# Six images end by accumulating copies and ten by VectorE's additions, in alternating order

## The chip, the cores and the metric

The kernel runs on one core of a Trainium2 chip. The metric is the time on the device in microseconds (us), the median of three runs. The span is the time from the first to the last instruction of one profiled execution.

## The reference

`x` is 16 images of 256 x 256. Each goes through three stages, each image by itself except where a recurrence runs over something else:

```python
h = tok_ref(x)                                   # three levels of a Haar transform, weighted bands, back
h = h + attn_ref(layernorm(h), Wq, Wk, Wv, Wo)   # causal attention, 16 heads
h = h + ffn_ref(layernorm(h), ...)
# ffn_ref, xt running over the 16 images:
def step(c, xt):
    ft = sigmoid(xt @ wf.T + c @ uf.T + bf)
    it = sigmoid(xt @ wi.T + c @ ui.T + bi)
    gt = tanh(xt @ wc.T + c @ uc.T + bc)
    return ft * c + it * gt
h = tanh(x @ wo.T + c_final @ uo.T + bo)
```

What matters here is the last line. `c_final` is known only when the recurrence has gone over all 16 images, and only then can the tanh of any image be taken. So for every image there remain, at the very end, one addition of `c_final @ uo.T + bo` (in the kernel `cu`, one 256 x 256 block for all images), one tanh, and one addition of the image's residual.

## The kernel before

An image is [128 partitions x 512 elements] of float32, `IMG` = 512, 256 KB. The main part runs 18 overlapping slots: in each, one image is prepared and its attention scores are made, one image's attention is finished, and one goes through a step of the recurrence. The order of the work on every engine is written out by hand in lists of names (`PE_ORDER`, `DVE_ORDER` and so on; the last slots have lists of their own, `DVE_LAST`, `ACT_LAST`). The names that the change touches are `CHI` (ScalarE, `split_state_hi`) and `CLO` (VectorE, `split_state_lo`): after each step of the recurrence they split the state `c2` into a high and a low part, `c_hi` and `c_lo`, for the next step's products.

Residuals: the tensor `hidden` has room for 8 images (`RING`). Images 0 to 7 have to make room, so SyncE copies each of their residuals to `out` in DRAM when it is complete (name `SPILL`, line 621, semaphore `spilled`); images 8 to 15 stay in `hidden` until the end. The product with `wo` of each image is kept in `xo`, which has room for all 16. `tok_x` and `tok_t` (4 KB a partition each) belong to the first stage, which is over long before the end.

The end of the program (from line 952 on VectorE):

- TensorE makes `c2 @ uo` once the last state is there, VectorE adds `bo_row` and has `cu` (kept in `xn`), line 952.
- VectorE adds `cu` to the 16 images of `xo` in order, line 961 (`pre_ready`), ScalarE takes the tanh of each, line 804 (`tanh_ready`).
- Images 0 to 7: GpSimd waits for each tanh and issues a copy to `out` that adds to what lies there, line 694 (`accumulated`). So the residual that was copied out early is added by the copy.
- Images 8 to 15: after its 16 additions VectorE adds the residual from `hidden`, line 965 (`summed`), and SyncE issues a plain copy to `out` for each, line 632 (`stored`).
- SyncE waits for all 16 copies, and the program ends.

SyncE's list ends with `MT.16`, the copy of the last image's row maxima, `max_rows`, to `q_stack` (line 604), for which TensorE's scores of that image wait.

Of the kernel before, what the change touches and what calls it, by code (L numbers as in the profile page):

```python
# [22 lines left out]
ALU = mybir.AluOpType  # L23
# [4 lines left out]
IMAGES = 16  # L28
# [4 lines left out]
TILES = S // P  # L33
KT = D // P
IMG = TILES * D
# [19 lines left out]
TOK_STEPS = TOK_FWD + TOK_SCALE + TOK_INV  # L55
# [8 lines left out]
SPLIT = WQ, WK, WV, WF, WI, WC, WX, UF, UI, UC = range(10)  # L64
WHOLE = WO, UX = range(2)
RING = 8

S1_BANKS = 12
S1_RING = 2
# [84 lines left out]
SLOTS = IMAGES + 2  # L154
# [83 lines left out]
def build(nc, x, weights, tok_w, tok_b, col_b, bo, halves, out):  # L238
    ctx = ExitStack()
    with ctx:  # L240
# [6 lines left out]
        def sem(name):  # L247
            return ctx.enter_context(nc.semaphore(name))


        hidden = sb("hidden", [P, RING * IMG])
# [115 lines left out]
        c_ready = sem("c_ready")  # L367
        cu_ready = sem("cu_ready")
        pre_ready, tanh_ready, summed = sem("pre_ready"), sem("tanh_ready"), sem("summed")
        stored, accumulated = sem("stored"), sem("accumulated")  # L370

        block = ctx.enter_context(nc.Block())
# [180 lines left out]
        def move_hidden(sp, first_image, of_pair=range(2), tiles=range(TILES)):  # L553

            blocks = P // BR
            for i in of_pair:
                for tile in tiles:
                    off = (first_image % RING + i) * IMG + tile * D
                    for ch in range(2):
# [2 lines left out]
                                     tok_x[first:first + 2 * blocks - 1:2, :].rearrange("b (r c) -> b r c", c=BC))\  # L562
                          .then_inc(hidden_in[i], 16)

        HIDDEN_DMAS = TILES * 2 * 16

        def stack_part(eng, slot, done, parts, stack, blocks, part):
# [6 lines left out]
        def rows_of(image):  # L574
            return out[bass.ds(image, 1)].rearrange("o (i p) c -> p (o i) c", p=P)

        @block.sync
        def _(sp):
# [48 lines left out]
                    move_hidden(sp, slot.at(lambda t: t + 1))  # L627


            for k in range(RING, IMAGES):  # L630
                sp.wait_ge(summed, k - RING + 1)
                sp.dma_start(rows_of(k), xo[:, k * IMG:(k + 1) * IMG].rearrange("p (i c) -> p i c", i=TILES))\
                  .then_inc(stored, 16)
            sp.wait_ge(stored, 16 * (IMAGES - RING))
            sp.wait_ge(accumulated, 16 * RING)


        @block.gpsimd
        def _(pool):
# [49 lines left out]


            pool.wait_ge(spilled, 16 * RING)
            for k in range(RING):
                pool.wait_ge(tanh_ready, k + 1)
                pool.dma_start(rows_of(k), xo[:, k * IMG:(k + 1) * IMG].rearrange("p (i c) -> p i c", i=TILES),
                               accum_op=ALU.add).then_inc(accumulated, 16)

# [2 lines left out]
        def _(act):  # L699
# [16 lines left out]
            for name, n, slot in steps("ACT"):  # L716
# [53 lines left out]
                elif name == "X" and slot.back:  # L770
                    full(act, slot, "X")
                    act.copy(xo[:, bass.ds(slot.at(lambda t: (t - 2) * IMG), IMG)], bank("X"))\
                       .then_inc(stage_emptied[JOB_BANK["X"]], 1)
                elif name == "MT" and slot.middle:
                    wait(act, mt_full, slot, lambda t: t)
                    wait(act, max_stacked, slot, lambda t: 16 * (t - 1))
                    act.copy(max_rows[:, :], mt_rows[:, 0:S]).then_inc(mt_emptied, 1)
                elif name == "EXP3" and slot.has("SUM"):
                    tok_exps(act, slot)
                elif name == "HALF" and slot.middle:  # L780


                    wait(act, pv_done, slot, lambda t: PV_GROUPS * (t - 1) + 2 * n + 2)
                    wait(act, attn_ready, slot, lambda t: 2 * (t - 1))
                    wait(act, sum_ready, slot, lambda t: 3 * (t - 1) + n)
                    act.activation(first_v[:, :], pv[:, 0], ACT.Copy, scale=low16)
                    act.activation(second_sum[:, n], pv[:, 1], ACT.Copy, scale=low8[n]).then_inc(parts_ready, 1)
                elif name == "LN1" and slot.next_front:
                    ln_apply(act, slot, 0)
                elif name == "CHI" and slot.back:  # L790
                    split_state_hi(slot)
                elif name == "E" and slot.middle:
                    if n % 3 == 0:

                        wait(act, pv_done, slot, lambda t: PV_GROUPS * (t - 1) + n // 3 - 1)
                    wait(act, s2_full, slot, lambda t: S2_BANKS * (t - 1) + n + 1)
                    act.activation(probs[:, n % PROB_RING, :], s2[:, n % 2, :], ACT.Exp, scale=SCALE)\  # L797
                       .then_inc(probs_ready, 1)


            for k in range(IMAGES):
                at = slice(k * IMG, (k + 1) * IMG)
                act.wait_ge(pre_ready, k + 1)
                act.activation(xo[:, at], xo[:, at], ACT.Tanh).then_inc(tanh_ready, 1)


# [1 line left out]
        def _(dve):  # L808
# [42 lines left out]
            for name, n, slot in steps("DVE"):  # L851
# [20 lines left out]
                elif name == "C" and slot.back:  # L872
# [6 lines left out]
                    else:  # L879
# [4 lines left out]
                        wait(dve, c_half, slot, lambda t: t)  # L884
                        dve.scalar_tensor_tensor(out=c, in0=f, scalar=0.5, in1=i, op0=ALU.mult, op1=ALU.add)\
                           .then_inc(c_ready, 1)
                elif name == "CLO" and slot.back:
                    split_state_lo(slot)
                elif name in ("XT1", "XT2") and slot.has(name):
                    which = int(name[2]) - 1  # L890
# [65 lines left out]
            flat_cu = cu[:, :, :].rearrange("p i c -> p (i c)")  # L956

            dve.wait_ge(stage_emptied[JOB_BANK["X"]], job_number(JOB_BANK["X"]))
            for k in range(IMAGES):
                at = slice(k * IMG, (k + 1) * IMG)  # L960
                dve.tensor_tensor(xo[:, at], xo[:, at], flat_cu, ALU.add).then_inc(pre_ready, 1)  # L961
            for k in range(RING, IMAGES):
                at = slice(k * IMG, (k + 1) * IMG)
                dve.wait_ge(tanh_ready, k + 1)
                dve.tensor_tensor(xo[:, at], xo[:, at], hidden[:, (k - RING) * IMG:(k - RING + 1) * IMG], ALU.add)\
                   .then_inc(summed, 1)


        @block.tensor
# [249 lines left out]
```

## Time and profile before

| what | us |
|---|---|
| median of three runs (576.6 to 577.77) | 577.67 |
| the profiled execution | 577.38 |
| its span | 575.6 |
| the end: from VectorE's first addition of `cu` to the end of the span | 23.1 |

The page's first part gives busy time by engine, with its share of the span. The timeline gives instructions in order of time, neighbours of one kind merged, with start and length; the length of a merged row runs from the first start to the last end. A table of stretches gives, for each stretch of time, what each engine was busy in it, the mean share of the 16 DMA engines, and the rate of all copies together. That share can exceed 1, since an engine works at several packets at once.

### The profile page before, as it was taken

What the parts mean: (1) busy time and instruction counts of PE and PEld (TensorE: products, weight loads), DVE (VectorE), ACT (ScalarE), POOL (GpSimd) and SP (SyncE); (2) the same over time, 40 slices, a digit from 0 to 9 for tenths busy, and PEclk for the clock granted to TensorE, in tenths of its full rate; (3) what the DMA queues carried; (4) which work ended last, traced back from release to release, by engine and by line L of the source; (5) the groups of instructions that cost most, each with busy time, mean ns of one, the idle gap of its engine ahead of it and who ended that gap; (6) DMA issues with size and microseconds to landing.
All of it is one profiled execution on the core that took longest, in us unless ns stands there. A gap on an engine that the chain in (4) does not pass through costs nothing.

```text
span 575.6 us, 12419 instructions
## 1 busy us (share of the span) xinstructions
PE 483.1 (84%) x4472; PEld 401.5 (70%) x4472; DVE 435.6 (76%) x1581; ACT 314.3 (55%) x660; POOL 290.5 (50%) x486
## 2 busy tenths in 40 slices
PE   0068787999899999999999999999999998998820
PEld 0056556778787878788778778787878786777820
DVE  6757689777988798878887878879887768765284
ACT  0432376475747566665647465657475655563361
POOL 7355578855475636573666448454752320341042
PEclk9997699999999999999999989999999999999875
DMA  6542412070406150434125130614050404000039
GB/s 251 193 112 74 109 47 70 15 188 2 132 3 144 60 129 3 115 89 99 33 67 138 45 86 1 149 38 112 1 141 10 112 2 111 3 1 2 0 48 244
DMA packets 46445, 45.76 MB, mean 79 GB/s; under 512 B 5296, under 2 KB 44848, under 8 KB 46128
## 3 DMA queue, kind: packets, MB, share of 16 engines
q1 hardware_dynamic: 36720, 36.32, 23.2%
q10 hardware_dynamic: 7488, 6.56, 4.6%
q0 software_dynamic: 2176, 2.10, 2.6%
q8 instruction: 35, 0.57, 0.4%
q14 instruction: 26, 0.21, 0.1%
HBM read 9.04 MB, written 6.29 MB: 27 GB/s over the span
## 4 chain that ended last, share of the span: by engine, by line
PE 57%; DVE 19%; ACT 6%; issue 5%; POOL 5%; DMA 3%; SPq 3%; DVEq 0%; ACTq 0%
PE stage L997 35%; PE s L1097 6%; PE pv L1142 6%; PE s L1123 4%; PE s L1094 3%; SPq L571 3%; PE stage L991 2%; DVE row_max L912 2%; POOL ln L532 2%; ACT xn L545 2%; DVE xo L961 2%; DVE hidden L866 1%; DMA q_stack<-q_parts 1%; DVE row_sum L938 1%; DVE neg_max_parts L857 1%
## 5 line engine op out<-in xcount | busy, mean ns | idle before, releaser
L683 POOL TENSOR_SCALAR_AFFINE_SELECT probs<-probs 128x256 f32<-128x256 f32 (+1 forms) x192 | 100.1, 530 | 138.1 <-ACT probs L797 135.3
L797 ACT ACTIVATE probs<-s 128x512 f32<-128x512 f32 x192 | 107.6, 599 | 24.4 <-PE s L1123 22.6
L912 DVE TENSOR_REDUCE row_max<-s 128x2 f32<-128x512 f32 x128 | 83.9, 685 | 36.6 <-PE s L1097 36.5
L997 PE MATMUL stage<-xt_hi,w_hi 128*128 128x256 f32 x320 | 99.3, 310 | 5.3 <-DVE c_lo L846 2.2
L997 PE MATMUL stage<-xt_hi,w_lo 128*128 128x256 f32 x320 | 92.4, 289 | 0.0
L997 PE MATMUL stage<-xt_lo,w_hi 128*128 128x256 f32 x320 | 92.2, 288 | 0.0
L767 ACT ACTIVATE gate<-stage,gate_b 128x256 f32<-128x256 f32 x96 | 40.3, 471 | 80.2 <-PE stage L997 80.2
L1097 PE MATMUL s<-k_stack,q_stack 96*128 96x256 bf16 (+1 forms) x512 | 75.1, 254 | 7.6 <-DMA q_stack<-q_parts 3.0
L920 DVE CUSTOM_DVE_ANT_0 s<-s,mask_qk 128x128 f32<-128x128 f32 x256 | 65.7, 321 | 7.4 <-issue 7.4
L997 PEld LDWEIGHTS stage<-xt_hi,w_hi 128*128 128x128 f32 x320 | 63.5, 198 | 10.0 <-issue 6.7
L1123 PE MATMUL s<-q_stack,k_stack 98*128 98x256 bf16 (+1 forms) x512 | 66.4, 251 | 2.9 <-ACT probs L797 1.5
L997 PEld LDWEIGHTS stage<-xt_hi,w_lo 128*128 128x128 f32 x320 | 63.5, 198 | 0.3
L997 PEld LDWEIGHTS stage<-xt_lo,w_hi 128*128 128x128 f32 x320 | 63.2, 197 | 0.0
L1142 PE MATMUL pv<-probs,v_pad 128*32 128x256 f32 (+1 forms) x1024 | 55.3, 334 | 2.8 <-POOL probs L683 2.8
L1097 PEld LDWEIGHTS s<-k_stack,q_stack 96*128 96x128 bf16 x512 | 43.3, 101 | 18.6 <-DMA q_stack<-q_parts 8.5
L997 PE MATMUL stage<-c_hi,w_hi 128*128 128x256 f32 x192 | 54.6, 284 | 0.0
L997 PE MATMUL stage<-c_hi,w_lo 128*128 128x256 f32 x192 | 54.5, 284 | 0.0
L997 PE MATMUL stage<-c_lo,w_hi 128*128 128x256 f32 x192 | 54.4, 283 | 0.0
L1123 PEld LDWEIGHTS s<-q_stack,k_stack 98*128 98x128 bf16 x512 | 37.9, 100 | 14.8 <-ACT probs L797 4.2
L545 ACT ACTIVATE xn<-hidden,ln 128x256 f32<-128x256 f32 x64 | 34.9, 595 | 17.9 <-DVE ln L537 17.7
L1142 PEld LDWEIGHTS pv<-probs,v_pad 128*32 128x32 f32 x1024 | 27.2, 109 | 25.0 <-issue 8.0
L997 PE MATMUL stage<-w_hi,xt_hi 128*128 128x256 f32 x128 | 39.6, 309 | 0.1
(129 smaller groups left out, 1159.5 us busy)
## 6 DMA issues: line engine op xcount, KB each, us to landing
q_stack<-q_parts SPq DMA_DIRECT2D x96, 128.0 KB, 3.2
k_stack<-k_parts SPq DMA_DIRECT2D x48, 128.0 KB, 3.1
k_stack<-k_parts ACTq DMA_DIRECT2D x48, 128.0 KB, 3.2
tok_x<-x_in SPq DMA_DIRECT2D x8, 512.0 KB, 3.2
hidden<-tok_x SPq DMA_DIRECT2D x60, 64.0 KB, 2.1
out<-hidden SPq DMA_DIRECT2D x8, 256.0 KB, 2.8
out<-xo POOLq DMA_DIRECT2D x8, 256.0 KB, 7.7
out<-xo SPq DMA_DIRECT2D x8, 256.0 KB, 5.0
```

The lines of the kernel that those rows point to most:

```text
L545: last = eng.activation(xn[:, i, :], src[:, i, :], ACT.Identity, scale=ln[:, 1, i:i + 1], bias=ln[:, 2, i:i + 1])
L571: eng.dma_start(stack[b:QK_ROWS:len(blocks), slot.par].rearrange("r h t -> r (h t)"), parts[:, part].rearrange("p m t -> p (m t)")).then_i ...
L683: pool.affine_select(out=own_keys, in_=own_keys, compare_op=ALU.is_ge, fill=0.0, base=0, pattern=[[0, heads], [1, P]], channel_multiplier= ...
L767: last = act.activation(gate[:, g, m, :], bank(name)[:, m * S:(m + 1) * S], ACT.Tanh, scale=0.5 if name in "FI" else 1.0, bias=gate_b[:, g ...
L797: act.activation(probs[:, n % PROB_RING, :], s2[:, n % 2, :], ACT.Exp, scale=SCALE)\
L912: dve.tensor_reduce(row_max[:, 1, 2 * n - 8:2 * n - 6], s1[:, n % S1_RING, :].rearrange("p (h k) -> p h k", h=2), AX_X, ALU.max)\
L920: last = dve.tensor_tensor_reduce(at, at, mask_qk[:, :], 1.0, LOWEST, ALU.add, ALU.max, row_max[:, 0, 4 * n + m:4 * n + m + 1])
L997: last = pe.matmul(dst, lhs, rhs, start=(clear and n == 0), stop=(n == len(terms) - 1), skip_group_check=not clear)
L1094: pe.matmul(by_head[:, :, P:S], ident_b[:, :], mask_qk[:, :].unsqueeze(1).to_broadcast([P, 2, P]), start=True, stop=False, skip_group_chec ...
L1097: last = pe.matmul(by_head[:, m, :], q_stack[0:QK_ROWS, slot.par, h, i * P:(i + 1) * P], k_stack[0:QK_ROWS, slot.par, h, 0:keys], start=(i ...
L1123: last = pe.matmul(by_head[:, m, :], k_stack[0:S2_ROWS, par, place(h), i * P:(i + 1) * P], q_stack[0:S2_ROWS, par, place(h), S - queries:S ...
L1142: last = pe.matmul(pv[32 * j:32 * (j + 1), which, S - queries:S], lhs, probs[:, b, m * queries:(m + 1) * queries], start=(which == 0 and i ...
```

## The change

- `LAST_ORDER` sets the order in which VectorE and ScalarE go through the images at the end: images 0 to 5, which still end by accumulating copies, take turns with images 8 to 12; then 13, 14, 15, 6 and 7.
- Images 6 and 7 end like 8 to 15, by VectorE's addition and a plain store. Their residuals are read back from `out` into `tok_t` by two plain copies (`reloaded`), issued by SyncE after its list and once all of the first stage's steps and all spills are done.
- VectorE no longer adds `cu` to all images first: from the third addition on, each is followed by the residual's addition of the image two places back, where that one has it.
- The splits of the state after the last step, which nothing reads, are left out.

The whole diff, but for blank lines and the declaration of the semaphore `reloaded`:

```diff
@@ -64,6 +64,9 @@
 SPLIT = WQ, WK, WV, WF, WI, WC, WX, UF, UI, UC = range(10)
 WHOLE = WO, UX = range(2)
 RING = 8
+ACCUMULATED = 6
+LAST_ORDER = (0, 8, 1, 9, 2, 10, 3, 11, 4, 12, 5, 13, 14, 15, 6, 7)
+ADDED_ORDER = [image for image in LAST_ORDER if image >= ACCUMULATED]
 S1_BANKS = 12
 S1_RING = 2
@@ -367,6 +370,7 @@
         c_ready = sem("c_ready")
         cu_ready = sem("cu_ready")
         pre_ready, tanh_ready, summed = sem("pre_ready"), sem("tanh_ready"), sem("summed")
         block = ctx.enter_context(nc.Block())
@@ -562,6 +566,12 @@
                                      tok_x[first:first + 2 * blocks - 1:2, :].rearrange("b (r c) -> b r c", c=BC))\
                           .then_inc(hidden_in[i], 16)
+        def kept(image):
+            if image < RING:
+                return tok_t[:, (image - ACCUMULATED) * IMG:(image - ACCUMULATED + 1) * IMG]
+            return hidden[:, (image - RING) * IMG:(image - RING + 1) * IMG]
         HIDDEN_DMAS = TILES * 2 * 16
         def stack_part(eng, slot, done, parts, stack, blocks, part):
@@ -627,12 +637,17 @@
                     move_hidden(sp, slot.at(lambda t: t + 1))
-            for k in range(RING, IMAGES):
-                sp.wait_ge(summed, k - RING + 1)
+            sp.wait_ge(tok_step, TOK_STEPS * IMAGES // 2)
+            sp.wait_ge(spilled, 16 * RING)
+            for k in range(ACCUMULATED, RING):
+                sp.dma_start(kept(k).rearrange("p (i c) -> p i c", i=TILES), rows_of(k)).then_inc(reloaded, 16)
+            for n, k in enumerate(ADDED_ORDER):
+                sp.wait_ge(summed, n + 1)
                 sp.dma_start(rows_of(k), xo[:, k * IMG:(k + 1) * IMG].rearrange("p (i c) -> p i c", i=TILES))\
                   .then_inc(stored, 16)
-            sp.wait_ge(stored, 16 * (IMAGES - RING))
-            sp.wait_ge(accumulated, 16 * RING)
+            sp.wait_ge(stored, 16 * (IMAGES - ACCUMULATED))
+            sp.wait_ge(accumulated, 16 * ACCUMULATED)
         @block.gpsimd
@@ -689,8 +704,8 @@
             pool.wait_ge(spilled, 16 * RING)
-            for k in range(RING):
-                pool.wait_ge(tanh_ready, k + 1)
+            for k in range(ACCUMULATED):
+                pool.wait_ge(tanh_ready, LAST_ORDER.index(k) + 1)
                 pool.dma_start(rows_of(k), xo[:, k * IMG:(k + 1) * IMG].rearrange("p (i c) -> p i c", i=TILES),
                                accum_op=ALU.add).then_inc(accumulated, 16)
@@ -787,7 +802,7 @@
                     act.activation(second_sum[:, n], pv[:, 1], ACT.Copy, scale=low8[n]).then_inc(parts_ready, 1)
                 elif name == "LN1" and slot.next_front:
                     ln_apply(act, slot, 0)
-                elif name == "CHI" and slot.back:
+                elif name == "CHI" and slot.back and slot.t + 1 < SLOTS:
                     split_state_hi(slot)
                 elif name == "E" and slot.middle:
                     if n % 3 == 0:
@@ -798,9 +813,9 @@
                        .then_inc(probs_ready, 1)
-            for k in range(IMAGES):
+            for n, k in enumerate(LAST_ORDER):
                 at = slice(k * IMG, (k + 1) * IMG)
-                act.wait_ge(pre_ready, k + 1)
+                act.wait_ge(pre_ready, n + 1)
                 act.activation(xo[:, at], xo[:, at], ACT.Tanh).then_inc(tanh_ready, 1)
@@ -884,7 +899,7 @@
                         wait(dve, c_half, slot, lambda t: t)
                         dve.scalar_tensor_tensor(out=c, in0=f, scalar=0.5, in1=i, op0=ALU.mult, op1=ALU.add)\
                            .then_inc(c_ready, 1)
-                elif name == "CLO" and slot.back:
+                elif name == "CLO" and slot.back and slot.t + 1 < SLOTS:
                     split_state_lo(slot)
                 elif name in ("XT1", "XT2") and slot.has(name):
                     which = int(name[2]) - 1
@@ -956,14 +971,22 @@
             flat_cu = cu[:, :, :].rearrange("p i c -> p (i c)")
             dve.wait_ge(stage_emptied[JOB_BANK["X"]], job_number(JOB_BANK["X"]))
-            for k in range(IMAGES):
+            dve.wait_ge(reloaded, 16 * (RING - ACCUMULATED))
+            def add_kept(n):
+                k = LAST_ORDER[n]
+                at = slice(k * IMG, (k + 1) * IMG)
+                if k >= ACCUMULATED:
+                    dve.wait_ge(tanh_ready, n + 1)
+                    dve.tensor_tensor(xo[:, at], xo[:, at], kept(k), ALU.add).then_inc(summed, 1)
+            for n, k in enumerate(LAST_ORDER):
                 at = slice(k * IMG, (k + 1) * IMG)
                 dve.tensor_tensor(xo[:, at], xo[:, at], flat_cu, ALU.add).then_inc(pre_ready, 1)
-            for k in range(RING, IMAGES):
-                at = slice(k * IMG, (k + 1) * IMG)
-                dve.wait_ge(tanh_ready, k + 1)
-                dve.tensor_tensor(xo[:, at], xo[:, at], hidden[:, (k - RING) * IMG:(k - RING + 1) * IMG], ALU.add)\
-                   .then_inc(summed, 1)
+                if n >= 2:
+                    add_kept(n - 2)
+            add_kept(IMAGES - 2)
+            add_kept(IMAGES - 1)
         @block.tensor
```

How it stands on the engines, first VectorE at the end of the program. `xo<-xo,xn` adds `cu` to an image, `xo<-xo,hidden` and `xo<-xo,tok_t` add a residual. Before:

```order
L878 SCALAR_TENSOR_TENSOR gate<-gate,c 128x512 [waits stage_emptied1]
L882 SCALAR_TENSOR_TENSOR gate<-gate 128x512 [waits stage_emptied0,stage_emptied2]
L885 SCALAR_TENSOR_TENSOR c<-gate 128x512 [waits c_half]
L846 SCALAR_TENSOR_TENSOR c_lo<-c,c_hi 128x512 [waits c_hi_ready]
L952 TENSOR_TENSOR xn<-stage,bo_row 128x512 [waits stage_full1]
L961 TENSOR_TENSOR xo<-xo,xn 128x512 [waits stage_emptied2,stage_emptied1,cu_ready]
L961 TENSOR_TENSOR xo<-xo,xn 128x512 x15
L965 TENSOR_TENSOR xo<-xo,hidden 128x512 [waits tanh_ready] x8
```

VectorE at the same place now; the rows left out go on in pairs of `cu` additions with one residual between:

```order
L900 SCALAR_TENSOR_TENSOR c<-gate 128x512 [waits c_half]
L967 TENSOR_TENSOR xn<-stage,bo_row 128x512 [waits stage_full1]
L985 TENSOR_TENSOR xo<-xo,xn 128x512 [waits stage_emptied2,reloaded,stage_emptied1,cu_ready]
L985 TENSOR_TENSOR xo<-xo,xn 128x512 x3
L981 TENSOR_TENSOR xo<-xo,hidden 128x512 [waits tanh_ready]
L985 TENSOR_TENSOR xo<-xo,xn 128x512 x2
L981 TENSOR_TENSOR xo<-xo,hidden 128x512 [waits tanh_ready]
...
L985 TENSOR_TENSOR xo<-xo,xn 128x512
L981 TENSOR_TENSOR xo<-xo,hidden 128x512 [waits tanh_ready]
L981 TENSOR_TENSOR xo<-xo,tok_t 128x512 [waits tanh_ready] x2
```

The `c_lo` split is gone, the residual's additions have moved in between the additions of `cu`, and there are ten of them.

Next SyncE's queue from its last copies of `q_parts` on, before:

```order
L571 DMA q_stack<-q_parts 16x8x512 [waits q2_ready]
L571 DMA q_stack<-q_parts 16x8x512
L604 DMA q_stack<-max_rows 2x16x256 [waits mt_emptied]
L571 DMA q_stack<-q_parts 16x8x512 [waits stage_emptied1]
L604 DMA q_stack<-max_rows 2x16x256 [waits mt_emptied]
L632 DMA out<-xo 128x2x256 [waits summed] x8
L240 UNCONDITIONAL_BRANCH [waits accumulated,stored]
```

SyncE's queue at the same place now:

```order
L581 DMA q_stack<-q_parts 16x8x512 [waits q2_ready]
L581 DMA q_stack<-q_parts 16x8x512
L614 DMA q_stack<-max_rows 2x16x256 [waits mt_emptied]
L581 DMA q_stack<-q_parts 16x8x512 [waits stage_emptied1]
L614 DMA q_stack<-max_rows 2x16x256 [waits mt_emptied]
L643 DMA tok_t<-out 128x2x256 [waits spilled,tok_step]
L643 DMA tok_t<-out 128x2x256
L647 DMA out<-xo 128x2x256 [waits summed] x10
L243 UNCONDITIONAL_BRANCH [waits accumulated,stored]
```

The two reads have come in behind the last copy of `max_rows`, and there are ten stores instead of eight. GpSimd's last rows are the same but for the count: six accumulating copies instead of eight.

## Rows read from the trace of the kernel before

**Rows 1.** The page: span, busy time by engine, one line of the DMA issues.
```profile
span 575.6 us, 12419 instructions
PE 483.1 (84%) x4472; PEld 401.5 (70%) x4472; DVE 435.6 (76%) x1581; ACT 314.3 (55%) x660; POOL 290.5 (50%) x486
...
tok_x<-x_in SPq DMA_DIRECT2D x8, 512.0 KB, 3.2
```

**Rows 2.** Timeline of all engines, 549 to 576: start us, length us, engine, line.
```profile
549.67 0.63 ACT L712 ACTIVATE c_hi<-c 128x512 fp32r<-128x512 f32 x1 [1.55 <-DVE c L885]
...
549.78 1.97 PE L997 MATMUL stage<-w_all,c 128*128 128x256 f32 x8 [1.11 <-DVE c L885]
550.20 0.57 ACT L772 COPY xo<-stage 128x512 f32<-128x512 f32 x1
550.33 0.69 DVE L846 SCALAR_TENSOR_TENSOR c_lo<-c,c_hi 128x512 fp32r<-128x512 f32 x1 [0.69 <-ACT c_hi L712]
551.78 0.69 DVE L952 TENSOR_TENSOR xn<-stage,bo_row 128x512 f32<-128x512 f32 x1 [0.76 <-PE stage L997]
552.51 9.72 DVE L961 TENSOR_TENSOR xo<-xo,xn 128x512 f32<-128x512 f32 x16
553.23 9.66 ACT L804 ACTIVATE xo<-xo 128x512 f32<-128x512 f32 x16 [2.46 <-DVE xo L961]
554.53 10.02 POOL L694 DMA_DIRECT2D out<-xo  x8 [22.76 <-ACT xo L804]
562.15 4.89 DVE L965 TENSOR_TENSOR xo<-xo,hidden 128x512 f32<-128x512 f32 x8
562.86 9.15 SPq L632 DMA_DIRECT2D out<-xo  x8
```

**Rows 3.** Stretches, 556 to 575: busy by engine, PEclk, DMA share, GB/s.
```profile
556.00:557.00 1.00, 0.00 (x0) 0.00 (x0) 1.00 (x3) 1.00 (x3) 1.00 (x3) 0.50 0.64 39
557.00:560.00 3.00, 0.00 (x0) 0.00 (x0) 3.00 (x6) 3.00 (x6) 3.00 (x7) 0.50 1.13 143
560.00:565.00 5.00, 0.00 (x0) 0.00 (x0) 5.00 (x9) 2.89 (x5) 4.54 (x4) 0.50 1.21 179
565.00:570.50 5.50, 0.00 (x0) 0.00 (x0) 2.04 (x4) 0.00 (x0) 0.00 (x0) 0.50 1.18 242
570.50:574.00 3.50, 0.00 (x0) 0.00 (x0) 0.00 (x0) 0.00 (x0) 0.00 (x0) 0.50 1.09 383
574.00:575.00 1.00, 0.00 (x0) 0.00 (x0) 0.00 (x0) 0.00 (x0) 0.00 (x0) 0.50 0.45 158
```

**Rows 4.** Waits of SyncE's queue, 550 to 576: in total, times, longest.
```profile
SPq L240 <- DMA out<-xo: 3.1, 1, 3.1
```

**Rows 5.** DMA queues, 565 to 570.5 (q0 accumulating, q1 plain): packets, MB, share.
```profile
q0 software_dynamic: 766, 0.73, 83.9%
q1 hardware_dynamic: 614, 0.60, 34.4%
```

**Rows 6.** One line each: ns min/median/max, first and last start; landing in us.
```profile
L961 DVE TENSOR_TENSOR xo<-xo,xn x16: 681/683/692, 552.5 to 561.5; 128x512 f32<-128x512 f32 x16
...
L632 SPq DMA_DIRECT2D out<-xo x8: 382/1200/1642, 562.9 to 571.3; - x8
...
DMA to landing us min/median/max: 3.9/5.0/7.5
...
L621 SPq DMA_DIRECT2D out<-hidden x8: 590/592/605, 125.4 to 333.1; - x8
...
DMA to landing us min/median/max: 2.4/2.8/3.5
```

**Rows 7.** Timeline near the place of the reload: SyncE's last list entry, then TensorE.
```profile
502.18 0.66 SPq L604 DMA_DIRECT2D q_stack<-max_rows  x1
...
505.69 0.61 PE L1123 MATMUL s<-q_stack,k_stack 98*128 98x256 bf16 x4
```

**Rows 8.** Stretch 500 to 520, columns as in rows 3.
```profile
500.00:520.00 20.00, 18.49 (x195) 14.41 (x193) 10.38 (x26) 12.49 (x28) 7.48 (x14) 1.00 0.01 3
```

More of the change, by code:

```diff
@@ L369, in build @@
         pre_ready, tanh_ready, summed = sem("pre_ready"), sem("tanh_ready"), sem("summed")
+        reloaded = sem("reloaded")
         stored, accumulated = sem("stored"), sem("accumulated")
```

## The prediction

> **What bounds the kernel now.** The change touches only the end of the program and one idle moment at 503 us, so I read the end. The page gives the span and who is busy [rows 1]. The timeline of all engines gives the order there [rows 2]: TensorE's last product ends near 551.8, VectorE then adds `cu` to 16 images from 552.51, ScalarE follows with 16 tanh from 553.23, GpSimd issues its first accumulating copy at 554.53, VectorE adds eight residuals from 562.15, SyncE issues its first plain store at 562.86. VectorE is done at 562.15 + 4.89 = 567.04, but the span is 575.6. What fills the last 8.6 us is the copying: the table of stretches shows the DMA engines busy without a break from some point after 556 to after 574 [rows 3], and SyncE, after its eighth issue, still waits 3.1 us for `out<-xo` [rows 4]. So the end is set by the sum of the copies' work on the DMA engines, from the first data to the last, and no longer by VectorE.
>
> Two prices come out of the table, with 262.1 KB for an image. From 560 to 565 no plain store has yet moved a byte: 179 GB/s, so **an accumulating image takes 262.1/179 = 1.46 us**. From 570.5 to 574 nothing but plain stores is left: 383 GB/s, so **a plain image takes 0.68 us** [rows 3]. Both kinds share the same engines, and the sharing costs nothing visible: from 565 to 570.5 0.73 MB went accumulating and 0.60 MB plain [rows 5]; 0.73/0.179 + 0.60/0.383 is 4.1 + 1.6 = 5.7 us, done in 5.5.
>
> Where does the copying begin and end? From 556 to 557 it moved 39 KB at a DMA share of 0.64, so I put the first data at 556.6; from 574 to 575 it moved 158 KB, which at 383 GB/s is 0.4 us with a thinning tail, so I put the last at 574.7. That is 18.1 us for 8 accumulating and 8 plain images. Eight plain are 5.4, so the accumulating ones took 12.7, or **1.58 us each on average**; they are dearer than 1.46 because of the first 3 us, at 143 GB/s, 1.83 us each [rows 3].
>
> **The change part by part.**
>
> *Six accumulate, ten are stored.* Two images go from the dear kind to the cheap one. At the average the copies take 6 x 1.58 + 10 x 0.68 = 16.3 us; at the steady price 6 x 1.46 + 6.8 = 15.6. Before: 18.1. The gain is 1.8 to 2.5 us. I take 2.2: the early plain stores come while the accumulating queue was running thin (143 instead of 179), so part of that loss, but not surely all, is filled up. An estimate by the Trainium skill's "DMA: Bandwidth & Descriptors", section "Specifications", stands apart from this: it gives some 358 GB/s as a core's limit at HBM, by which a plain image would take 0.73 us and the ten 0.5 us more than I count. The trace shows 383 over 3.5 us, so the row decides.
>
> *Is there always work for the DMA engines?* This is what the alternating order has to provide. VectorE's pitch is (561.5 - 552.5)/15 = 0.60 us [rows 6]. It now runs 26 additions instead of 24. The first plain image is the fifth addition and done at 552.51 + 4 x 0.60 + 0.68 = 555.6, against 562.8 before; then one every three additions, 1.8 us, until six are out, and four more within 3.6 us. The accumulating images also come every 1.8 us (tanh number 0, 2, 4, 6, 8, 10) instead of every 0.6. A pair of them is 1.46 + 0.68 = 2.1 us of copying per 1.8 us, so once it has begun the queue grows rather than empties. The first accumulating image is issued as before, at 554.53: the start of the copying at 556.6 stays. The second needs the third addition's tanh (553.23 + 2 x 0.60 + 0.63 = 555.1), before GpSimd took it up anyway. I count no idle time.
>
> *VectorE's end.* The last addition starts at 552.51 + 25 x 0.60 and ends at about 568.3, 1.2 us later than now. Each addition of a residual waits for a tanh: the closest are numbers 13 to 15. The last `cu` addition is the 23rd and ends at 566.5, its tanh at 567.1, the residual starts at 567.6: 0.4 us to spare. After 568.3 a store still needs its issue and transfer; eight stores of the same size in the idle middle of the program landed 2.4 to 3.5 us after issue, the eight at the end 3.9 at best [rows 6]. So no earlier than 570.7 to 572.2 for the last landing, against about 572.9 by the copying (556.6 + 16.3; 572.2 at the low price). The copying still decides, but by little: this floor takes the gain away from me if it is the slower of the two.
>
> *Early reload.* Two plain reads, 512 KB, go out on SyncE after its last `max_rows` copy (issued 502.18, 0.66 us), so at 502.9 [rows 7]. They are queued behind it, and nothing else is queued on SyncE. The DMA share from 500 to 520 is 0.01 [rows 8], and they are wanted at 552.5: no cost. GpSimd's queue is not passed by them. If they did delay `max_rows`, the price is at most their own 2 x 0.68 = 1.4 us on TensorE, whose first scores for the last image start at 505.69, 2.8 us after the reload's issue [rows 7]; I put that at zero, since the small copy is ahead of them. The nearest load, 512 KB of `x_in`, lands 3.2 us after its issue [rows 1], so these are in by about 507.
>
> *Last state splits left out.* `c_hi` (0.63 us at 549.67) and `c_lo` (0.69 at 550.33) disappear. VectorE would have been free at 551.0 and waits for TensorE until 551.78 anyway; ScalarE's copy of the last X may come earlier, and the first addition at 552.51 waits for `xn`, not for it [rows 2]. Zero.
>
> **Sum.** 575.6 - 2.2 = 573.4 for the span. The profiled execution took 577.38 with 1.8 outside the span, so 575.2; the median of the three runs is 577.67, 0.3 more. I forecast **575.4 us**. A difference of 0.2% (1.2 us) is about what a measurement of this kernel can tell from none.
>
> **The rivals.**
>
> *A. SyncE's issues become the chain.* At the end they now take 1.20 us at the median, though 0.59 in the middle of the program [rows 6]. If 1.20 is their own price when they follow each other, then the last five stores, ready at 565.9 or sooner to 568.3, go out at 564.7, 565.9, 567.1, 568.3, 569.5, and the last lands 3.9 later, at 573.4: span 573.8, time 575.8. For it: the row. Against: 0.59 to 0.60 when the engines are not crowded, so 1.20 looks like the result of full queues. It is hardly to be told from my forecast by time.
>
> *B. No change: gaps between accumulating copies.* The two windows before 560 may be slow because an image that arrives alone doesn't fill the engines. Now every one arrives 1.8 us after its forerunner. At 1.83 each the sum is 6 x 1.83 + 6.8 = 17.8 us, a gain of 0.3 only; time 577.3. For it: 143 against 179 GB/s. Against: the plain stores are there from about 557.5 to fill.
>
> *C. Slower: mixing is dear.* If a plain image that is interleaved with accumulating ones held the engines as long as they do, six of them would cost 6 x (1.46 - 0.68) = 4.7 us more: 15.6 + 4.7 = 20.3, which is 2.2 more than now; time 579.8. It turns the sign from 0.40 us more per interleaved image (2.4/6). Against: the shared stretch, 5.5 us where the separate prices ask 5.7.
>
> *D. GpSimd is held up.* Its eight issues took 10.02 us with VectorE adding throughout [rows 2], 1.25 each. Now six are needed within 16 us, so even doubled they would fit: 554.5 + 6 x 2.5 = 569.5, then 1.46 and landing, about 572.5. Beside this, the Trainium skill's "SBUF — State Buffer", section "Who interferes with whom", says that a VectorE instruction with two inputs in SBUF gets in the way of a GpSimd instruction that reads SBUF. Longer stretches of such additions would then hold up the copies' preparation; the trace of before has both side by side and still shows 179 GB/s.
>
> **How the numbers follow.** Forecast (span shorter by 1.5 to 3.0): 0.58. A: 0.14. B: 0.15. C: 0.05. D or a delayed score product, losing 1 to 1.4 of the gain: 0.08. Faster by over 0.2% are the forecast, A and half of D and some of B: 0.78; within it 0.16; slower 0.06. The range goes from 574.3, where the early loss is filled in full and the median swings by half a us, to 577.2, which is just short of B.
>
> **What would show it.** Right: a table of stretches with both kinds moving from about 558, near 250 GB/s in the mixture, no stretch with the DMA share well below 1 until the end; last data at 572 to 573; VectorE's last addition near 568.3 with no idle time; SyncE's final wait of some 2 to 3 us. Wrong, for A: SyncE's issues at 1.2 us while the DMA share drops. For B: shares of 0.7 between 558 and 566. For C: under 200 GB/s in the mixture. For the reload: a first score product of the last image later than 505.7, or a reload that lands after 552. Anything that moves the time by over 1 us before 550 us would speak against the whole reading.

## The result and the profile after

The changed kernel took 574.89 us (median of 22 runs), the kernel before 576.90 us in the same rounds. The ratio is 0.9957 with a 95% interval of 0.9940 to 0.9974, so faster by 0.43%; it leaves out the one run that fell in a slower state of the chip (581.06 us), and it is not the quotient of the two medians.

Single runs of either kernel scatter by several us, and this scatter goes with the granted clock of TensorE: in the 22 runs of the changed kernel the span was 570.2 us at a mean granted clock of 0.971 and 576.4 at 0.954. The moment in the profile at which the end begins scatters too: VectorE's first addition of `cu` stands at 549.9 to 554.3 us in the eleven profiles of this study, though nothing ahead of it differs but the reading back of residuals and the two splits of the state. All comparisons below are therefore made on **the end**: from VectorE's first addition of `cu` to the end of the span. The page rounds a span to 0.1 us; in the subtractions here it has the trace's second decimal. Before, the end was 575.65 - 552.51 = 23.1 us [rows 1, 2]; after, 572.31 - 551.39 = 20.9 us, 2.2 less. Each kernel was profiled once. The one pair that shows how steady the end is are the changed kernel and the same with the two splits of the state put back, 20.9 and 20.8 us, though their first additions lie 1.6 us apart; so differences of 0.1 or 0.2 us are not told apart here.

The timeline of the changed kernel, start us, length us, engine, line; it answers to [rows 2]:

```profile
547.83 0.69 DVE L900 SCALAR_TENSOR_TENSOR c<-gate 128x512 f32<-128x512 f32 x1
...
550.67 0.69 DVE L967 TENSOR_TENSOR xn<-stage,bo_row 128x512 f32<-128x512 f32 x1 [2.15 <-PE stage L1020]
551.39 2.50 DVE L985 TENSOR_TENSOR xo<-xo,xn 128x512 f32<-128x512 f32 x4
552.12 2.44 ACT L819 ACTIVATE xo<-xo 128x512 f32<-128x512 f32 x4 [3.94 <-DVE xo L985]
553.41 3.85 POOL L709 DMA_DIRECT2D out<-xo  x3 [22.73 <-ACT xo L819]
553.81 0.68 DVE L981 TENSOR_TENSOR xo<-xo,hidden 128x512 f32<-128x512 f32 x1
...
554.52 14.15 SPq L647 DMA_DIRECT2D out<-xo  x10
...
565.85 1.28 DVE L981 TENSOR_TENSOR xo<-xo,tok_t 128x512 f32<-128x512 f32 x2
```

GpSimd's first copy is issued 2.0 us after the first addition, as before; SyncE's first store comes 3.1 us after it instead of 10.4; VectorE ends at 567.1, 15.7 us after its first addition, without a pause. The stretches of the same profile (last two columns: DMA share, GB/s) answer to [rows 3]:

```profile
555.00:556.00 1.00, 0.00 (x0) 0.00 (x0) 1.00 (x3) 0.87 (x2) 1.00 (x1) 0.50 0.75 82
...
557.00:560.00 3.00, 0.00 (x0) 0.00 (x0) 3.00 (x6) 2.40 (x4) 1.79 (x3) 0.50 1.16 228
560.00:565.00 5.00, 0.00 (x0) 0.00 (x0) 5.00 (x9) 3.10 (x5) 2.06 (x2) 0.50 1.19 251
565.00:568.00 3.00, 0.00 (x0) 0.00 (x0) 2.13 (x4) 0.63 (x1) 0.00 (x0) 0.50 1.19 252
568.00:571.00 3.00, 0.00 (x0) 0.00 (x0) 0.00 (x0) 0.00 (x0) 0.00 (x0) 0.50 1.09 378
571.00:572.00 1.00, 0.00 (x0) 0.00 (x0) 0.00 (x0) 0.00 (x0) 0.00 (x0) 0.50 0.22 76
```

From 557 to 568 both kinds of copies move together at 228 to 252 GB/s, where before it was 143 and then, until the plain stores began to move at about 565, 179. Read as in the prediction, with the same 0.3 us for the thinning tail, the copying lasts from about 555.4 to 571.5, 16.1 us, against 18.1. SyncE's wait at the end is 3.0 us, in the place of [rows 4]:

```profile
SPq L243 <- DMA out<-xo: 3.0, 1, 3.0
```

### The profile page after: what moved, and what is told of

The parts are those of the page before. It is cut to its first block, busy times and chain, and to the rows that moved or that the text cites. A ratio compares the mean times of both kernels' runs of the same rounds, so it can differ in the third digit from the quotient of the medians.

```text
span 572.3 us, 12408 instructions
## 1 busy us (share of the span) xinstructions
PE 480.6 (84%) x4457; PEld 400.7 (70%) x4472; DVE 435.2 (76%) x1582; ACT 314.0 (55%) x659; POOL 288.4 (50%) x484
## 4 chain that ended last, share of the span: by engine, by line
PE 58%; DVE 20%; ACT 6%; issue 5%; POOL 5%; DMA 3%; SPq 2%; ACTq 0%; DVEq 0%
PE stage L1020 36%; PE s L1120 6%; PE pv L1165 6%; PE s L1146 4%; PE s L1117 3%; PE stage L1014 2%; POOL ln L536 2%; DVE row_max L927 2%; ACT xn L549 2%; SPq L581 2%; DVE xo L985 2%; DVE hidden L881 2%; DVE row_sum L953 1%; DMA tok_x<-x_in 1%; DVE bn L523 1%
## 5 line engine op out<-in xcount | busy, mean ns | idle before, releaser
L549 ACT ACTIVATE xn<-hidden,ln 128x256 f32<-128x256 f32 x64 | 34.9, 594 | 18.4 <-DVE ln L541 18.1
```

Of the source, the lines that this page charges most:

```text
L549: last = eng.activation(xn[:, i, :], src[:, i, :], ACT.Identity, scale=ln[:, 1, i:i + 1], bias=ln[:, 2, i:i + 1])
```

## The experiments

Two readings stood against each other: that the end is the sum of all copies' work on the DMA engines, and that it hangs on something else: the order, VectorE's last addition, GpSimd's queue. Each kernel below starts from the changed one. The last column is the moment at which VectorE's last addition is done, counted from its first addition of `cu`. A kernel for which no ratio stands ran only once, for its profile.

| kernel | accumulating + plain | the end, us | time against before, 95% interval | VectorE done after |
|---|---|---|---|---|
| before | 8 + 8 | 23.1 | | 14.5 |
| order alone | 8 + 8 | 22.2 | 0.9986 (0.9965 to 1.0008) | 14.7 |
| count alone | 6 + 10 | 21.7 | 0.9976 (0.9955 to 0.9998) | 15.7 |
| the change | 6 + 10 | 20.9 | 0.9957 (0.9940 to 0.9974) | 15.7 |
| splits put back | 6 + 10 | 20.8 | | 15.7 |
| late reload | 6 + 10 | 22.7 | | 15.7 |
| five, plain image first | 5 + 11 | 20.6 | 0.9959 (0.9936 to 0.9983) | 16.5 |
| five, same start | 5 + 11 | 20.4 | | 16.3 |
| four | 4 + 12 | 19.9 | 0.9941 (0.9915 to 0.9968) | 16.9 |
| copies don't add | 0 + 16 | 18.6 | | 15.7 |
| GpSimd adds | 0 + 16 | 26.0 | 1.0049 (1.0022 to 1.0076) | 23.0 |

The ratios carry the ends. On the 577 us of before they are worth 0.8 us (order), 1.4 (count), 2.5 (the change), 2.4 (five), 3.4 (four) and -2.8 (GpSimd adds); the end before less theirs, taken before rounding, is 0.9, 1.5, 2.2, 2.5, 3.3 and -2.8. So nothing that matters happens ahead of the end. By the times alone, though, only the signs of some are shown: the interval of the order alone takes in 1, that of the count alone ends just below it, and those of the change, five and four overlap.

### The count alone

```diff
-LAST_ORDER = (0, 8, 1, 9, 2, 10, 3, 11, 4, 12, 5, 13, 14, 15, 6, 7)
+LAST_ORDER = (0, 1, 2, 3, 4, 5, 8, 9, 10, 11, 12, 13, 14, 15, 6, 7)
...
-                if n >= 2:
-                    add_kept(n - 2)
-            add_kept(IMAGES - 2)
-            add_kept(IMAGES - 1)
+            for n in range(IMAGES):
+                add_kept(n)
```

> One part alone: six accumulating and ten plain images, residuals 6 and 7 read back, but VectorE adds cu to all 16 images first and the ten residuals after (order 0 to 5, 8 to 15, 6, 7). Measure of the end: from VectorE's first addition of cu to the end of the span, 23.1 us before, 20.9 after. Theory (the sum of the copies' work on the DMA engines sets the end): the slow first 3 us stay, two images of 1.46 become two of 0.68, so 23.1 - 1.6 = 21.5 us. Rival 'order' (the gain comes from the interleaving, the count gives little): about 23. Rival 'VectorE' (the last addition and its store's latency set the end): last addition ends 15.7 us after the first begins, store lands 3.9 later, 0.4 to the end: 20.0.

It took 573.57 - 551.89 = 21.7 us, near the theory's 21.5 and far from both rivals' 23 and 20.0. Its stretches:

```profile
556.00:559.00 3.00, 0.00 (x0) 0.00 (x0) 3.00 (x6) 3.00 (x6) 3.00 (x5) 0.50 1.11 140
559.00:565.00 6.00, 0.00 (x0) 0.00 (x0) 6.00 (x11) 3.28 (x6) 2.45 (x2) 0.50 1.21 179
...
567.00:572.00 5.00, 0.00 (x0) 0.00 (x0) 0.63 (x2) 0.00 (x0) 0.00 (x0) 0.50 1.09 383
```

The thin first 3 us (140 GB/s) and the two rates, 179 and 383, stand as before; there is only less of the slow kind and more of the fast one. SyncE's first store is as late as before, and still 1.5 us are gained: this part of the gain needs no earlier start of the plain stores.

### The order alone

```diff
-ACCUMULATED = 6
-LAST_ORDER = (0, 8, 1, 9, 2, 10, 3, 11, 4, 12, 5, 13, 14, 15, 6, 7)
+ACCUMULATED = 8
+LAST_ORDER = (0, 8, 1, 9, 2, 10, 3, 11, 4, 12, 5, 13, 6, 14, 7, 15)
```

> The other part alone: eight and eight images as before, nothing read back, but in alternating order (0, 8, 1, 9, ...) with the residual's additions between those of cu. Theory (sum of the copies' work): only the thin first 3 us (143 instead of 179 GB/s) are filled: 8 x 1.46 + 8 x 0.68 = 17.1 us of copying instead of 18.1, so the end takes 22.1 us; 23.1 if nothing is filled. Rival 'order': about 21. Rival 'VectorE': last addition ends 14.5 us after the first begins, + 3.9 + 0.4 = 18.8.

It took 574.57 - 552.33 = 22.2 us, against the theory's 22.1. The stretch that had been thin now runs at 228 GB/s with both kinds in it:

```profile
557.00:560.00 3.00, 0.00 (x0) 0.00 (x0) 3.00 (x6) 1.85 (x4) 2.41 (x2) 0.50 1.15 228
560.00:574.00 14.00, 0.00 (x0) 0.00 (x0) 6.95 (x12) 4.60 (x8) 4.78 (x4) 0.50 1.14 245
```

The two parts give 1.5 and 0.9 us, 2.4 together, and the whole change 2.2: within what single profiles can tell they add up, as they should where one reduces the work and the other fills the thin start. What keeps the start thin is not shown here.

### The splits put back

```diff
-                elif name == "CHI" and slot.back and slot.t + 1 < SLOTS:
+                elif name == "CHI" and slot.back:
...
-                elif name == "CLO" and slot.back and slot.t + 1 < SLOTS:
+                elif name == "CLO" and slot.back:
```

> The changed kernel with the last two splits of the state (c_hi, c_lo) put back. Theory: they lie beside TensorE's product with uo, so the end stays 20.9 us from the first addition and the first addition stays 1.4 us behind the end of TensorE's last state product chain as after (c2 ready to first addition 2.9 us). Rival: they hold ScalarE's copy of the last X and with it the first addition, +0.5 us there.

```profile
549.45 0.69 DVE L900 SCALAR_TENSOR_TENSOR c<-gate 128x512 f32<-128x512 f32 x1
...
550.83 0.69 DVE L861 SCALAR_TENSOR_TENSOR c_lo<-c,c_hi 128x512 fp32r<-128x512 f32 x1 [0.69 <-ACT c_hi L727]
552.29 0.69 DVE L967 TENSOR_TENSOR xn<-stage,bo_row 128x512 f32<-128x512 f32 x1 [0.76 <-PE stage L1020]
553.01 1.29 DVE L985 TENSOR_TENSOR xo<-xo,xn 128x512 f32<-128x512 f32 x2
```

From the start of the last `c` to the first addition it is 553.01 - 549.45 = 3.56 us; in the changed kernel it is 551.39 - 547.83, 3.56 as well: the split is gone, and VectorE waits 2.15 us for TensorE instead of 0.76. The price of the splits was nothing, and the end is the same (573.85 - 553.01 = 20.8).

### Copies that don't add

Images 0 to 5 lack their residual in this kernel's output.

```diff
-                pool.dma_start(rows_of(k), xo[:, k * IMG:(k + 1) * IMG].rearrange("p (i c) -> p i c", i=TILES),
-                               accum_op=ALU.add).then_inc(accumulated, 16)
+                pool.dma_start(rows_of(k), xo[:, k * IMG:(k + 1) * IMG].rearrange("p (i c) -> p i c", i=TILES))\
+                    .then_inc(accumulated, 16)
```

> The changed kernel, but the six copies from GpSimd don't add: they store plainly, so images 0 to 5 lack their residual. Everything else, the queue too, is the same. Theory (adding in the copy is the dear part): 16 x 0.68 = 10.9 us of copying, which is then no longer the bound; the end is VectorE's last addition (15.7) + landing 2.8 to 3.9 + 0.4 = 18.9 to 20.0 us. Rival (GpSimd's queue itself is slow, adding or not): 20.9 us as after, with 179 GB/s or so as its rate.

The end took 571.48 - 552.84 = 18.6 us, a little below the expected 18.9 to 20.0, and not the rival's 20.9. GpSimd's queue is not what is slow: the same six copies, adding and not adding (GpSimd's issue in ns, and landing in us, min/median/max). The changed kernel:

```profile
L709 POOL DMA_DIRECT2D out<-xo x6: 1194/1202/1702, 553.4 to 561.5; - x6
...
DMA to landing us min/median/max: 5.0/6.7/7.4
```

The one whose copies don't add:

```profile
L709 POOL DMA_DIRECT2D out<-xo x6: 725/726/925, 554.9 to 562.9; - x6
...
DMA to landing us min/median/max: 2.8/3.3/3.4
```

Now the DMA engines have slack, and its stretch shows it by a share under 1:

```profile
557.00:568.00 11.00, 0.00 (x0) 0.00 (x0) 11.00 (x20) 7.00 (x12) 2.90 (x4) 0.50 0.86 288
```

So this run also measures the other limit by itself: VectorE's last addition, done 15.7 us after the first begins, plus **2.9 us** for the store's issue, its data and the end of the program.

### Four accumulate, twelve are stored

```diff
-ACCUMULATED = 6
-LAST_ORDER = (0, 8, 1, 9, 2, 10, 3, 11, 4, 12, 5, 13, 14, 15, 6, 7)
+ACCUMULATED = 4
+LAST_ORDER = (0, 8, 1, 9, 2, 10, 3, 11, 12, 13, 14, 15, 4, 5, 6, 7)
...
-                return tok_t[:, (image - ACCUMULATED) * IMG:(image - ACCUMULATED + 1) * IMG]
+                place = image - ACCUMULATED
+                return (tok_t, tok_x)[place // 2][:, place % 2 * IMG:(place % 2 + 1) * IMG]
```

> The changed kernel with four accumulating and twelve plain images (residuals of 4 to 7 read back, two into tok_t, two into tok_x), same alternation. End measured from VectorE's first addition of cu to the end of the span, 20.9 us for six. Theory (sum of copies until VectorE's last addition + 2.9 us is later, 2.9 being what the kernel without adding copies needed): the copies alone would give 20.9 - 2 x 0.78 = 19.4; 28 additions end at 16.9, + 2.9 = 19.8, so 19.8. Rival (only the copies count): 19.4 or less. Rival (VectorE's share is dearer than the gain): 21 or more.

```profile
555.00:562.00 7.00, 0.00 (x0) 0.00 (x0) 7.00 (x13) 4.30 (x7) 1.96 (x2) 0.50 1.19 239
...
563.00:566.00 3.00, 0.00 (x0) 0.00 (x0) 3.00 (x6) 1.52 (x3) 0.00 (x0) 0.50 1.09 383
566.00:567.00 1.00, 0.00 (x0) 0.00 (x0) 0.81 (x2) 0.00 (x0) 0.00 (x0) 0.50 0.77 254
```

The end took 569.72 - 549.86 = 19.9 us, the expected 19.8. The limit has changed hands: from 563 only plain stores are left, and at 566 they run dry of work for the first time (share 0.77), since VectorE delivers most of the last images 1.2 us apart and the engines need 0.68. Of the kernels with the right result it is the fastest of the study against the one before, 0.9941; its interval overlaps that of the change, and the 1.0 us between the two is seen in the end alone. By the same sum another exchange of this kind would bring nothing, as VectorE's 28 additions and the 2.9 us behind them are the limit now; that was not run.

### Five, and a plain image first

```diff
-ACCUMULATED = 6
-LAST_ORDER = (0, 8, 1, 9, 2, 10, 3, 11, 4, 12, 5, 13, 14, 15, 6, 7)
+ACCUMULATED = 5
+LAST_ORDER = (8, 0, 9, 1, 10, 2, 11, 3, 12, 4, 13, 14, 15, 5, 6, 7)
...
+                if n == 1:
+                    add_kept(0)
-                if n >= 2:
+                if n >= 3:
                     add_kept(n - 2)
```

> Five accumulating and eleven plain, and a plain image first: VectorE takes image 8 first and adds its residual right after the second addition of cu. Theory: the first data move at about 3.4 us instead of 3.97 after the first addition, the copies take 5 x 1.46 + 11 x 0.68 and the 0.6 that they took over such a sum with six, 15.4: 3.4 + 15.4 + 0.75 = 19.6 us; VectorE's last addition at 16.5 + 2.9 = 19.4 is just earlier. Rival (an early start brings nothing since the engines are then idle between the first images): 20.1.

This one missed: 570.76 - 550.12 = 20.6 us where 19.6 was expected, and above the rival's 20.1 as well. The stretches show why:

```profile
553.00:554.00 1.00, 0.00 (x0) 0.00 (x0) 1.00 (x3) 1.00 (x2) 1.00 (x1) 0.50 0.78 262
554.00:555.00 1.00, 0.00 (x0) 0.00 (x0) 1.00 (x3) 0.67 (x2) 0.76 (x2) 0.50 0.55 17
555.00:556.00 1.00, 0.00 (x0) 0.00 (x0) 1.00 (x3) 0.76 (x2) 0.57 (x1) 0.50 0.88 117
```

The first image did leave early and whole, 262 KB in one us. But then there was next to nothing: 17 KB in the next. GpSimd's first copy now waits for the second tanh and is issued 2.6 us after the first addition instead of 2.0, and by 555 it had moved next to nothing. I had counted the early start and not the hole behind it. A kernel with five and the old start tells whether the hole is the reason (it keeps `kept` as in the kernel above):

```diff
-ACCUMULATED = 6
-LAST_ORDER = (0, 8, 1, 9, 2, 10, 3, 11, 4, 12, 5, 13, 14, 15, 6, 7)
+ACCUMULATED = 5
+LAST_ORDER = (0, 8, 1, 9, 2, 10, 3, 11, 4, 12, 13, 14, 15, 5, 6, 7)
...
```

> Five accumulating and eleven plain, beginning like the changed kernel (0, 8, 1, 9, ...), so that GpSimd's first copy is issued as early as there and no plain image goes first. Theory (the kernel with five and a plain image first lost its time in a hole of about 1 us after that first image): between six (20.9) and four (19.9), 20.9 - 0.78 = 20.1 us for the end. Rival (five is not better than six for another reason, such as VectorE's 27 additions): 20.6 again.

It lies between the two expectations: 573.61 - 553.16 = 20.4 us. Early in its copying there is a stretch thinner than with six: the second of these ran at 229 GB/s in the changed kernel, at the same distance from the first addition (558.2 to 560.2):

```profile
557.00:558.00 1.00, 0.00 (x0) 0.00 (x0) 1.00 (x3) 1.00 (x2) 0.98 (x2) 0.50 0.92 100
...
560.00:562.00 2.00, 0.00 (x0) 0.00 (x0) 2.00 (x4) 1.23 (x2) 1.37 (x2) 0.50 1.08 201
```

So the kernel with the plain image first began to move data about 1 us earlier and was still done no sooner (0.2 us later): the hole behind the first image took back most of the early start, and where the rest went is not shown. Beside that, both kernels with five lie 0.3 to 0.5 us over the sum's 20.1. The thin first microseconds are the likely place; what sets their filling is not settled.

### The reload in the midst of the copies

```diff
             sp.wait_ge(spilled, 16 * RING)
+            sp.wait_ge(pre_ready, 4)
...
-            dve.wait_ge(reloaded, 16 * (RING - ACCUMULATED))
...
+                if k in range(ACCUMULATED, RING):
+                    dve.wait_ge(reloaded, 16 * (RING - ACCUMULATED))
```

> The changed kernel with the two residuals read back late: SyncE waits for the fourth addition of cu, so the 512 KB are read in the midst of the copies; VectorE waits for them only before the residuals of images 6 and 7. Theory (one sum for all copies): 2 x 0.68 = 1.4 us more, 22.3 us for the end. Rival (reads and stores go in opposite directions and don't add up): 20.9.

It took 575.98 - 553.25 = 22.7 us: 1.8 more than with the early reload, a little over the theory's 1.4 (the 0.4 over it has no explanation here), and not the rival's nothing. VectorE was done after 15.7 us as before, and with the reads in it the rate of all copies together did not rise above that of the mixture:

```profile
558.00:572.00 14.00, 0.00 (x0) 0.00 (x0) 11.00 (x19) 6.41 (x11) 4.71 (x4) 0.50 1.17 249
```

Reads and stores draw on the same account. The early place costs nothing because it is idle: in the changed kernel the two reads were issued right behind `max_rows` and landed 3 us later, some 46 us before they are wanted, and TensorE's first score product of the last image starts 504.62 - 501.11 = 3.51 us after the issue of `max_rows`, as it did before (505.69 - 502.18) [rows 7]:

```profile
501.11 0.66 SPq L614 DMA_DIRECT2D q_stack<-max_rows  x1
501.87 1.07 SPq L643 DMA_DIRECT2D tok_t<-out  x2
...
504.62 0.61 PE L1146 MATMUL s<-q_stack,k_stack 98*128 98x256 bf16 x4
```

### GpSimd adds

If copies that add are dear and GpSimd is idle, it could add and then store plainly. All eight early residuals are read back for this.

```diff
-                return tok_t[:, (image - ACCUMULATED) * IMG:(image - ACCUMULATED + 1) * IMG]
+                home, place = (tok_weights, image) if image < 5 else (tok_x, 0) if image == 5 else (tok_t, image - 6)
+                return home[:, place * IMG:(place + 1) * IMG]
...
+                pool.tensor_tensor(xo[:, at], xo[:, at], kept(k), ALU.add).then_inc(pool_summed, 1)
+                pool.wait_ge(pool_summed, k + 1)
+                pool.dma_start(rows_of(k), xo[:, at].rearrange("p (i c) -> p i c", i=TILES)).then_inc(accumulated, 16)
```

> No accumulating copy at all: all eight early residuals are read back (five into tok_weights, one into tok_x, two into tok_t), GpSimd, idle at the end, adds those of images 0 to 5 itself and then stores them plainly; VectorE's part is as in the changed kernel. Theory: 16 x 0.68 = 10.9 us of copying don't bind; GpSimd's additions (1.28 us each for such a tile in the trace of before, every 1.8 us) fit in; the end is VectorE's, 15.7 + 2.9 = 18.6 us, 2.3 less than the changed kernel. Rival (VectorE and GpSimd hold each other up when both add two tensors of SBUF): VectorE's additions stretch from 0.60 towards 0.9 us while GpSimd's are under way, six times 0.7 or more, so the end takes 21 us or more.

The rival was right, and by more than it said: 580.21 - 554.26 = 26.0 us, slower than before. The groups of this kernel from 554 on (count, busy us, mean ns) and a piece of its timeline:

```profile
L988 DVE TENSOR_TENSOR xo<-xo,xn 128x512 f32<-128x512 f32 x16 | 15.6, 1015 | 0.0
...
L711 POOL TENSOR_TENSOR xo<-xo,tok_weights 128x512 f32<-128x512 f32 x5 | 7.5, 1503 | 22.2 <-ACT xo L822 22.2
L984 DVE TENSOR_TENSOR xo<-xo,hidden 128x512 f32<-128x512 f32 x8 | 7.4, 922 | 0.0
```

```profile
557.59 0.93 POOL L713 DMA_DIRECT2D out<-xo  x1 [0.31 <-POOL xo L711]
557.75 2.62 DVE L984 TENSOR_TENSOR xo<-xo,hidden 128x512 f32<-128x512 f32 x1
...
558.54 1.27 POOL L711 TENSOR_TENSOR xo<-xo,tok_weights 128x512 f32<-128x512 f32 x1
560.12 0.73 POOL L713 DMA_DIRECT2D out<-xo  x1 [0.31 <-POOL xo L711]
```

VectorE's addition from 557.75 took 2.62 us instead of 0.68 and ended 0.6 us after GpSimd's own addition (558.54 to 559.81) did. The longest addition of `cu` took 1.76 us. VectorE was done 23.0 us after it began, where the same 26 additions take 15.7; with the 2.9 us behind the last one this is the 26.0 measured. GpSimd's six additions were drawn out too: five took 1.5 to 1.6 us, one 1.27. In every other kernel here GpSimd prepared copies while VectorE added, and VectorE's pitch stayed at 0.60 us. The Trainium skill's "SBUF — State Buffer", section "Who interferes with whom", has this difference: a VectorE instruction with two inputs in SBUF contends with a GpSimd instruction that reads SBUF, and not with one that only writes. By that rule the additions of the two engines hold each other up here, and the trace agrees; how much it costs, 7.3 us of VectorE's time, is this trace's own.

## Why the prediction was right, and where it was not

**What bounds the end: right.** The copies' sum set it: taking the adding out of six copies alone shortened the end by 2.3 us, and the exchange of two images alone by 1.5, where the two prices ask 1.6. The forecast took 2.2 us off the end, and the end lost 2.2. The forecast time of 575.4 us was counted from a median of three runs, 577.67; the longer rounds gave 574.89 against 576.90, and the ratio forecast (575.4/577.67 = 0.9961) lies inside the measured interval. That the absolute time came out within 0.5 us is in part luck, with single runs between 571.9 and 578.2. The prediction also named a sign against its reading, a shift of over 1 us ahead of the end. The profile has one, 552.51 against 551.39, but it is of the size of the scatter: with the splits put back, in a kernel otherwise the same, the first addition stands at 553.01.

**The two prices: right as they stand in the sum.** 179 and 383 GB/s returned in the kernel with the count alone. Late reload and order alone show that the work adds up, whichever queue or direction it belongs to, the reads at somewhat more than the price of a store. The estimate with 358 GB/s from the Trainium skill's "DMA: Bandwidth & Descriptors", section "Specifications", is again not borne out: 378 GB/s in the changed kernel and 383 with the count alone and with four, in stretches of 3 to 5 us where plain stores run alone.

**The split of the gain: right in size, with two things mixed in one price.** Between 1.8 for the count at the average price and 2.5 with the thin start filled in full I took 2.2, a choice inside that range and not a sum. The runs give 1.5 for the count, since it leaves the thin start as it is, and 0.9 for the order that fills it. The average price of 1.58 us had mixed these two.

**The floor by VectorE: this term was mis-sized.** I put the last landing by that road at 570.7 to 572.2 and wrote that the copying "still decides, but by little", from 2.4 to 3.9 us for a store. With the 0.9 us that the prediction saw between the last data and the end of the span, that is 3.3 to 4.8 us behind the last addition. The kernel whose copies don't add measured 2.9 us there, landing and the program's last steps included: the end would be 18.6 us by VectorE, 2.3 under what the copies need. So there was room, and two more exchanges brought the two limits together.

**Early reload, left-out splits: right, at zero.** The score product that the reload might have delayed came 3.51 us after `max_rows` in both kernels. In the midst of the copies the same reload costs 1.8 us.

**Rival A, SyncE's issues: refuted.** Why SyncE's issues took 1.20 us before, no run here takes apart, but it was not their own price: the ten in the changed kernel took 0.39 us each at the median.

```profile
L647 SPq DMA_DIRECT2D out<-xo x10: 372/386/967, 554.5 to 567.9; - x10
```

**Rival B, gaps: refuted for the change,** whose stretch from 557 to 560 ran at 228 GB/s; but the kernels with five lie 0.3 to 0.5 us over their sum, and in one of them the gap behind the first image is plain to see; so gaps of this kind are a real thing once there is less work in the queues. **Rival C, dear mixing: refuted** by 245 GB/s over 14 us in the kernel with the order alone, where every plain image was interleaved: by the separate prices equal parts of both give 2 x 262.1/(1.46 + 0.68) = 245 KB per us. **Rival D, GpSimd held up: not in the change**, where its issues took 1.20 us at the median beside VectorE's additions.

## What to carry to other kernels

Where a program ends in copies, price each kind of copy by the rate in a stretch where it runs alone, sum them, and compare the sum with the last producer's end plus one store; the slower of the two is the bound here, and work may be shifted from one to the other until they meet. A kind of copy that does arithmetic can be twice as dear as a plain one (1.46 against 0.68 us here), and additions on an engine that is ahead of the copies are the cheap exchange, as long as they don't go to GpSimd while VectorE adds two tensors of SBUF. Starting the copying early brought nothing here without a second piece of work right behind the first.

## What was not expected

- An addition of two tensors in SBUF on GpSimd held VectorE's up so that single ones took 1.75 to 2.62 us instead of 0.68, and 26 additions 23.0 us instead of 15.7. That is 7.3 us more, where the rival had counted six times 0.7, 4.2 us, or more.
- GpSimd's issue of a copy that adds takes 1.20 us, of the same copy without adding 0.73.
- One plain image moves within one us (262 KB from 553 to 554) when nothing else is queued.
